# Adding the second batch's input part of layer two inside PSUM, at the tail

## The diff under test

Only two rounds of input are left in the lead, those of batch 0. For batch 1 each tile of x times `w_x` opens the accumulation in PSUM (`stop=False`) at the tail, at four places between the transposes and the sums, and the attention times `w_heads` is added behind it (`start=False`). VectorE's four additions and the copy `z` of batch 1 go. ScalarE's squares and the scaling read PSUM. The constant column for the second eps is set in PSUM by a memset of VectorE, after the batch 0 sums have left these banks. `of_input` and `z` lose their batch axis.

```diff
@@ -126,9 +126,9 @@
 SPARE_ROWS_AT = {1: 0, 5: 1}
 
 
-W_ROUNDS, INPUT_ROUNDS = 3, BATCH * TILES // 2
+W_ROUNDS, INPUT_ROUNDS = 3, TILES // 2
 ROUNDS = W_ROUNDS + INPUT_ROUNDS
-ROUNDS_AT = [-8, -7, -3, -2]
+ROUNDS_AT = [-8, -7]
 LATE_RAWS_AT = [-6, -5]
 
 
...
@@ -551,12 +551,18 @@
 
                 return pe.transpose(out, att_q[:, b, t, :, :, :].rearrange("p d k r -> p (d k r)"), ident[:, :])
 
-            def both_layers(rows, weights, out):
-
-                return pe.matmul(out, rows, weights[:, :, :].rearrange("p a d -> p (a d)"), start=True, stop=True)
+            def both_layers(rows, weights, out, start=True, stop=True):
+
+                return pe.matmul(out, rows, weights[:, :, :].rearrange("p a d -> p (a d)"), start=start, stop=stop)
 
             def of_attention(b, t, out):
-                return both_layers(att[:, b, P * t:P * t + P], w_heads, out)
+                return both_layers(att[:, b, P * t:P * t + P], w_heads, out, start=b == 0)
+
+            def of_last_input(t):
+
+                if t == 0:
+                    pe.wait_ge(last_eps_set, 1)
+                both_layers(x_all[:, 1, P * t:P * t + P], w_x, last_z[t], stop=False)
 
             def join_weights(n):
                 bank = bank_of_round(n)
...
@@ -708,20 +714,25 @@
                 whole_chunk(m, c)
 
             last = DUOS - 1
+            of_last_input(0)
             for half in range(2):
                 pe.wait_ge(last_o_read, half + 1)
                 for i in range(2):
                     t = 2 * half + i
                     mm = pe.transpose(last_turned[half][:, P * i:P * i + P], o_sum[:, last % 2, P * t:P * t + P], ident[:, :])
                 mm.then_inc(last_o_turned, 1)
+            of_last_input(1)
             for half in range(2):
                 pe.wait_ge(last_normalised, half + 1)
                 for i in range(2):
                     mm = turned_back(1, 2 * half + i, last_back[half][:, P * i:P * i + P])
                 mm.then_inc(last_att_full, 1)
-            pe.wait_ge(z_ready, 2)
+                if half == 0:
+                    of_last_input(2)
             for half in range(2):
                 pe.wait_ge(last_att_ready, half + 1)
+                if half == 1:
+                    of_last_input(3)
                 for t in (2 * half, 2 * half + 1):
                     of_attention(1, t, last_z[t]).then_inc(last_z_full, 1)
 
...
@@ -778,10 +789,10 @@
             round_read(2)
             raw_copy(1)
 
-            def sum_squares(b, t, done):
-
-                act.activation(z_squared[:, t, :], z[:, b, t, :], ACT.Square, scale=D ** -0.5,
-                               accum_out=mean_squares[:, b, t:t + 1]).then_inc(done, 1)
+            def sum_squares(t):
+
+                act.activation(z_squared[:, t, :], banks[:, t, 0:2 * D + 1], ACT.Square, scale=D ** -0.5,
+                               accum_out=mean_squares[:, 1, t:t + 1]).then_inc(last_squares_ready, 1)
 
             act.wait_ge(setup_g, SETUP_ALL)
             for at in range(-LEAD, ALL_STEPS):
...
@@ -818,13 +829,14 @@
             for half in range(2):
                 act.wait_ge(last_att_full, half + 1)
                 act.copy(att[:, 1, halves[half]], last_back[half]).then_inc(last_att_ready, 1)
+            act.wait_ge(last_eps_set, 1)
             for t in range(TILES):
-                act.wait_ge(last_z_ready, t + 1)
-                sum_squares(1, t, last_squares_ready)
+                act.wait_ge(last_z_full, t + 1)
+                sum_squares(t)
             for half in range(2):
                 t = 2 * half
                 act.wait_ge(last_rstd_ready, half + 1)
-                act.activation(y[:, 1, t, :], z[:, 1, t, 0:D], ACT.Copy, scale=rstd[:, 1, t:t + 1]).then_inc(last_even_y_ready, 1)
+                act.activation(y[:, 1, t, :], banks[:, t, 0:D], ACT.Copy, scale=rstd[:, 1, t:t + 1]).then_inc(last_even_y_ready, 1)
 
         @block.vector
         def _(dve):
...
@@ -912,12 +924,14 @@
             for half in range(2):
                 ts = slice(2 * half, 2 * half + 2)
                 dve.wait_ge(z_full, half + 1)
-                dve.tensor_tensor(z[:, 0, ts, 0:2 * D], out_banks[half].rearrange("p (t n) -> p t n", t=2),
-                                  of_input[:, 0, ts, :, :].rearrange("p t a d -> p t (a d)"), ALU.add).then_inc(z_ready, 1)
+                dve.tensor_tensor(z[:, ts, 0:2 * D], out_banks[half].rearrange("p (t n) -> p t n", t=2),
+                                  of_input[:, ts, :, :].rearrange("p t a d -> p t (a d)"), ALU.add).then_inc(z_ready, 1)
                 dve.wait_ge(z_ready, half + 1)
                 for t in (2 * half, 2 * half + 1):
-                    dve.scalar_tensor_tensor(rope_a[:, t % 2, 0:2 * D + 1], z[:, 0, t, :], 1.0 / D, z[:, 0, t, :], ALU.mult, ALU.mult,
+                    dve.scalar_tensor_tensor(rope_a[:, t % 2, 0:2 * D + 1], z[:, t, :], 1.0 / D, z[:, t, :], ALU.mult, ALU.mult,
                                              accum_out=mean_squares[:, 0, t:t + 1]).then_inc(squares_ready, 1)
+
+            dve.memset(banks[:, 0:TILES, 2 * D:2 * D + 1], EPS * D ** 0.5).then_inc(last_eps_set, 1)
 
             last = DUOS - 1
             for half in range(2):
...
@@ -925,14 +939,10 @@
                 reciprocals(by_head(last_turned[half]), last, slice(2 * half, 2 * half + 2), last_rcp_ready)
                 dve.wait_ge(last_rcp_ready, half + 1)
                 normalise(by_head(last_turned[half]), last, slice(2 * half, 2 * half + 2), last_normalised)
-            for t in range(TILES):
-                dve.wait_ge(last_z_full, t + 1)
-                dve.tensor_tensor(z[:, 1, t, 0:2 * D], last_z[t],
-                                  of_input[:, 1, t, :, :].rearrange("p a d -> p (a d)"), ALU.add).then_inc(last_z_ready, 1)
             for half in range(2):
                 t = 2 * half + 1
                 dve.wait_ge(last_rstd_ready, half + 1)
-                dve.tensor_scalar(y[:, 1, t, :], z[:, 1, t, 0:D], rstd[:, 1, t:t + 1], None, ALU.mult).then_inc(last_odd_y_ready, 1)
+                dve.tensor_scalar(y[:, 1, t, :], banks[:, t, 0:D], rstd[:, 1, t:t + 1], None, ALU.mult).then_inc(last_odd_y_ready, 1)
 
         @block.gpsimd
         def _(pool):
...
@@ -981,7 +991,7 @@
             place(pool, 1, Q_SIDE, LOW, second_by_pool)
             pool.tensor_copy(ident_b[:, :], ident[:, :]).then_inc(setup_g, 1)
             pool.memset(v_slot[:, :, :, :, :], 0.0).then_inc(setup_g, 1)
-            pool.memset(z[:, :, :, 2 * D:2 * D + 1], EPS * D ** 0.5).then_inc(setup_g, 1)
+            pool.memset(z[:, :, 2 * D:2 * D + 1], EPS * D ** 0.5).then_inc(setup_g, 1)
             pool.wait_ge(setup_g, 4)
             for n in range(V_SLOTS):
                 at = 16 * (n % 2) + HD
```

More of the change, by code:

```diff
@@ L248, in body @@
         att = sb("att", [P, BATCH, SEQ])
-        of_input = sb("of_input", [P, BATCH, TILES, 2, D])
-        z = sb("z", [P, BATCH, TILES, 2 * D + 1])
+        of_input = sb("of_input", [P, TILES, 2, D])
+        z = sb("z", [P, TILES, 2 * D + 1])
         z_squared = sb("z_squared", [P, TILES, 2 * D + 1])
@@ L321, in body @@
         last_z_full = sem("last_z_full")
-        last_z_ready = sem("last_z_ready")
+        last_eps_set = sem("last_eps_set")
         last_squares_ready = sem("last_squares_ready")
@@ L756, in round_read @@
                 act.wait_ge(w_full, n + 1)
-                b, half = divmod(n - W_ROUNDS, 2)
+                half = n - W_ROUNDS
                 dst = (wf_cen[:, :] if n == 0 else w_x[:, 0, :] if n == 1 else w_heads[:, :, :].rearrange("p a d -> p (a d)") if n == 2
-                       else of_input[:, b, 2 * half:2 * half + 2, :, :].rearrange("p t a d -> p (t a d)"))
+                       else of_input[:, 2 * half:2 * half + 2, :, :].rearrange("p t a d -> p (t a d)"))
                 act.copy(dst, bank_of_round(n)).then_inc(w_read, 1)
@@ L1029, in _ @@
             pool.wait_ge(norm, 1)
-            pool.tensor_tensor(y[:, 0, :, :], z[:, 0, :, 0:D],
+            pool.tensor_tensor(y[:, 0, :, :], z[:, :, 0:D],
                                rstd[:, 0, :].unsqueeze(2).to_broadcast([P, TILES, D]), ALU.mult).then_inc(norm, 1)
```

## The computation

```python
x = L0_attn_x                                   # (16, 512, 128) fp32
x = _layernorm(x + attention(x, wq, wk, wv, wo))  # 16 heads of 8, rotary embedding, softmax over 512 keys
x = _layernorm(x + x @ sign(weight).T)
```

## The kernel as it stood

| what | value |
|---|---|
| median of 3 runs | 123.96 us (123.26 to 124.24) |
| the profiled execution | 123.96 us, span 122.1 us on its slowest core |
| spans of the cores | 120.4 to 122.1 us |
| granted TensorE clock | 0.990 to 1.000 by core |
| busy, share of the span | TensorE 93%, VectorE 77%, ScalarE 73%, GpSimd 34% |
| end of the last probabilities times values | about 113.0 us |

### One profiled run, no edit

The page is one execution under the profiler, slowest core; times in us unless marked ns, Lnnn a source line. Parts: engine busy times, 40 slices in busy tenths (PEclk is TensorE's granted clock), DMA queues, the critical chain, the costliest instruction groups (busy, mean ns, idle before and its releaser), DMA issues.

```text
span 122.1 us, 2425 instructions; the slowest of 8 cores (120.4 to 122.1 us)
## 1 busy us (share of the span) xinstructions
PE 113.0 (93%) x870; PEld 39.1 (32%) x870; DVE 94.4 (77%) x114; ACT 89.1 (73%) x188; POOL 42.0 (34%) x116
## 2 busy tenths in 40 slices
PE   6999899999999999998999999899999789999650
PEld 2253535425322232223322223323322232332430
DVE  6328954999999999998999999999899690350360
ACT  4032552353899999998899998899999688884471
POOL 1082799989620933320302202122031111006030
PEclk9999999999999999999999999999999999999999
DMA  3860144834674674852015006005100000000202
GB/s 95 203 236 0 43 103 101 213 60 142 126 197 134 195 208 119 207 132 56 0 13 164 11 7 164 15 5 156 26 0 11 3 5 0 5 5 0 86 0 86
DMA packets 10156, 10.18 MB, mean 83 GB/s; under 512 B 2300, under 2 KB 7712, under 8 KB 10144
## 3 DMA queue, kind: packets, MB, share of 16 engines
q1 hardware_dynamic: 9552, 9.46, 29.8%
q0 software_dynamic: 256, 0.26, 0.9%
q10 hardware_dynamic: 336, 0.30, 0.7%
HBM read 4.25 MB, written 4.72 MB: 73 GB/s over the span
## 4 chain that ended last, share of the span: by engine, by line
PE 78%; ACT 13%; DMA 3%; issue 2%; DVE 1%; POOL 1%; POOLq 1%; ACTq 0%
PE banks L522 18%; PE banks L482 15%; PE banks L502 9%; ACT probs L739 8%; PE banks L556 6%; PE banks L532 6%; PE banks L593 4%; PE banks L609 3%; PE banks L604 3%; DMA qk_slot<-max_t 3%; PE banks L589 3%; PE banks L539 2%; PE banks L597 2%; PE banks L630 2%; PE banks L547 1%
## 5 line engine op out<-in xcount | busy, mean ns | idle before, releaser
L865 DVE TENSOR_REDUCE neg_max<-banks 128x2 f32<-128x1024 f32 x64 | 74.7, 1222 | 3.3 <-PE banks L502 3.0
L739 ACT ACTIVATE probs<-banks 128x512 f32<-128x512 f32 x128 | 68.4, 597 | 6.2 <-PE banks L482 4.1
L482 PE MATMUL banks<-qk_slot 64*128 64x512 bf16 x128 | 38.2, 383 | 2.1 <-ACT probs L739 1.3
L502 PE MATMUL banks<-qk_slot 64*128 64x512 bf16 x128 | 35.8, 382 | 0.0
L522 PE MATMUL banks<-probs,v_slot 128*32 128x256 f32 x400 | 31.3, 390 | 0.0
L997 POOL CAST max_parts<-neg_max 128x8 bf16<-128x8 f32 x16 | 3.0, 190 | 49.8 <-DVE neg_max L865 49.6
L482 PEld LDWEIGHTS banks<-qk_slot 64*128 64x128 bf16 x128 | 8.7, 93 | 27.8 <-ACT probs L739 19.0
L522 PEld LDWEIGHTS banks<-probs,v_slot 128*32 128x32 f32 x400 | 8.2, 108 | 17.1 <-issue 10.1
L502 PEld LDWEIGHTS banks<-qk_slot 64*128 64x128 bf16 x128 | 6.8, 93 | 3.6 <-DVE neg_max L865 2.2
L532 PE MATMUL banks<-probs,v_slot 128*32 128x512 f32 x56 | 7.0, 601 | 0.0
L593 PE MATMUL banks<-warm 128*128 128x512 bf16 x13 | 5.5, 593 | 0.9 <-POOL warm L939 0.9
(11 more groups left out here) (86 smaller groups left out, 110.3 us busy)
## 6 DMA issues: line engine op xcount, KB each, us to landing
qk_slot<-qk_scr SPq DMA_DIRECT2D x12, 256.0 KB, 3.6
qk_scr<-parts SPq DMA_DIRECT2D x4, 384.0 KB, 4.7
qk_scr<-qk_slot SPq DMA_DIRECT2D x4, 256.0 KB, 3.9
qk_scr<-parts SPq DMA_DIRECT2D x4, 256.0 KB, 4.2
x_all<-x_t SPq DMA_DIRECT2D x2, 256.0 KB, 3.8
qk_scr<-parts SPq DMA_DIRECT2D x4, 128.0 KB, 3.9
qk_slot<-parts SPq DMA_DIRECT2D x15, 32.0 KB, 1.9
qk_slot<-parts POOLq DMA_DIRECT2D x8, 32.0 KB, 1.9
```

The costliest lines, as they stand in the source:

```text
L482: pe.matmul(bank, qk_slot[rows, m, 1, u, P * c:P * c + P], qk_slot[rows, m, 0, u, :], start=True, stop=True).then_inc(t_full, 1)
L502: mm = pe.matmul(pair[:, h, :], qk_slot[rows, m, 0, u, P * c:P * c + P], qk_slot[rows, m, 1, u, :], start=True, stop=True)
L739: act.activation(probs[:, m % 2, c, u, h, :], next(shifted_banks), ACT.Exp, scale=SCALE).then_inc(p_ready, 1)
L865: dve.tensor_reduce(neg_max[:, n % 3, :, c], score_pair(step), AX.X, ALU.max, negate=True).then_inc(s_read, 1)
```

## Measured

New time over old: 1.009, so slower.

The changed kernel is slower by 0.9%: its ratio to the kernel before is 1.009, 95% interval 1.0058 to 1.0122. A second job of ten executions gave 124.72 us and a ratio of 1.0046 (1.0001 to 1.009). The profiled execution took 125.05 us, with a span of 123.2 us. The forecast was 123.9 us, no change from the 123.96 us before.

The account below looks back on a forecast made before the run. The prediction took VectorE's row maxima to bound the kernel up to the tail, a serial chain. From 123.96 us it took 0.3 us off for the lead and added 0.3 us for the tail: 123.9 us, range 123.2 to 124.8 us.

Parts of the forecast that it names:

- a small gain in the lead: Lead: VectorE's row maxima set the pace, so taking out two rounds of matmuls and two copies gives back 0.2 to 0.4 us.
- a small loss at the tail: Tail: first square starts about 0.45 us earlier, but added input matmuls make the last square start 0.2 to 0.3 us later.
- the clock stays at 1.0: Lead: TensorE's granted clock, 1.0 there so far, was assumed unchanged in the sum of 123.96 - 0.3 + 0.3 us.
- the strongest way to a slower end: Lead: TensorE gaps halve the clock for two or three steps, about 126 us; slower by over 1% was given 0.14.
- the likely case: Whole kernel: time near 123.9 us, within 1% of the kernel before, given 0.72.
- the pace of the matmuls: Tail: each pair of matmuls takes 0.49 us (1.97 us for eight instructions), so the last sum completes near 118.2 us.
- Reading PSUM costs nothing that shows: Tail: squares and scaling that read PSUM were expected to add no visible time.

## Review

### Why the prediction was wrong

The forecast was no change, 123.9 us within 123.2 to 124.8: a small gain in the lead against a small loss at the tail. The changed kernel is 0.9% slower than the one before (ratio 1.009, interval 1.0058 to 1.0122). The main cause is TensorE's clock. The two rounds were removed as work off the critical path, and they were that; but they also kept TensorE busy in two steps in which VectorE sets the pace. Without them TensorE waited 0.39 and 0.74 us, and on seven of eight cores of the profiled execution its granted clock went to 0.50 at 28.6 to 30.5 us, on the slowest core up to 36 us. With eight matmuls whose result nobody reads in the place of the rounds, and nothing else altered, the changed kernel took 123.45 us and not 124.72 us: 1.27 us, 1.0%, and no core's clock fell in the lead.

Step by step:

- **"VectorE's reductions bound the kernel there, so the rounds give back 0.2 to 0.4 us."** Right, and can be seen on the five cores whose clock did not fall, in three profiled executions without the rounds: from the first reduction to the 61st of 64 each took 73.0 us, where all eight of the kernel before took 73.3 or 73.4, 0.35 us more. Of this 0.30 us is there when the ninth reduction begins, the one that had waited 0.16 us for scores in the kernel before.
- **That the clock stays at 1.0, which the sum took for granted.** This is the step that failed. The prediction named a fall as the strongest way to a slower end, for two or three steps, at about 126 us, and left it out of the likely case. The low clock lasted 3.4 us on some cores and 6.8 us on others. Up to the 61st reduction it cost 1.0 to 1.8 us on the first and 2.6 to 2.9 us on the others, against cores at full clock: near the 1.7 and 3.4 us that half speed throughout would cost, as VectorE, which had set the pace, now waited for scores (1.04 and 0.71 us before two reductions of the slowest core). And one core is enough: the kernel is as long as its slowest of eight.
- **"The tail loses 0.2 to 0.3 us."** Wrong in sign: from the copy of the last sums to the last scaling it was 6.32 us and became 6.19. The mis-sized term is the pace of the matmuls. It was taken as 0.49 us for a tile, 1.97 us divided by four, but the first tile of such a row takes longer than the others. The rows of the kernel before show it: the first tile's sum took from 115.55 us to the addition that waited for it, at 116.26 us, 0.71 us, and from there to the end of the last sum at 115.55 + 1.97 = 117.52 us there are three tiles, 0.42 us each. In the changed kernel there is 114.51 + 1.03 - 113.91 = 1.63 us from the first square to the end of the last sum, for three tiles of attention and one of input, so near 0.41 us for each of four. The last sum was complete 4.87 us after the copy began, not 5.2, against 4.50 before; the addition of 0.43 us that went is worth more than the 0.37 us between them. The input matmuls of tile 2 did delay the end of the second transposes back, by 0.16 us (2.63 us after that copy began, against 2.47), but TensorE was still busy with tiles 0 and 1 when they were needed, so nothing waited for it.
- **"Reading PSUM costs nothing that shows."** Right. The square took 386 ns for 418, ScalarE's scaling 366 for 401, and VectorE's 350 for 286, which ran beside ScalarE's and was not the longer. The Trainium skill, "VectorE: DVE Perf Modes", section "The TRN2 errata — SBUF-src ops pay a fixed extra latency per instruction", gives ScalarE a fixed 172 cycles from PSUM against 224 from SBUF, and VectorE 120 against 58. By those figures the estimate is 43 ns less on the one at 1.2 GHz and 65 ns more on the other at 0.96 GHz; the trace agrees on VectorE, with 64 ns more, and shows somewhat less than the estimate on ScalarE, 32 to 35 ns.

Could it have been the new tail? With the two rounds and their copies put back in the lead and the new tail kept, the ratio to the kernel before was 0.9942 (0.9872 to 1.0011), so the new tail doesn't cost. With the two rounds taken out of the kernel before and its old tail in place, six of eight cores were lowered, to a mean clock of 0.964 to 0.986, just as in the changed kernel.

On the slowest cores of the two profiled executions (spans 122.1 and 123.2 us) it adds up so. Up to the 61st reduction the changed kernel lost 2.5 us (75.8 for 73.3): about 2.8 us to the clock, less the 0.35 us won in the lead. Behind that it won 0.8 us, as a wait of 0.72 us for a DMA was absent, and 0.13 us at the tail, and its first reduction began 0.5 us earlier. Neither the missing wait nor the start was in the prediction's sum, and together they hid 1.3 of the 2.8 us. The start differs from execution to execution, so that part is luck; why the wait went is open.

### What to carry to other kernels

Before taking work from an engine "that has time", ask whether that engine's clock depends on the work: on the slowest core TensorE's busy time in a stretch of 4 us went from 3.92 to 3.26 us, and the clock went to half. Where work is removed from TensorE beside a slower engine, put matmuls without a use in its place first, and compare: here eight of them gave 1.27 us. They are not free: up to the 61st reduction they took 0.16 us of the 0.35 us that the change wins at full clock. And on several cores read the clock of each one: the mean over a span hardly moves (0.966), and one unlucky core sets the time.

### What the runs showed of the hardware that was not expected

- Waits of 0.39 and 0.74 us between matmuls, with TensorE busy for 3.26 of 4 us, came ahead of a fall to 1.2 GHz. The waits alone don't decide it: core 1 of the same execution had both, was busy for 2.79 of 4 us, and kept 2.4 GHz. The Trainium skill, "TensorE: Matmul & The Clock Gate", section "A second HAM failure mode: psum-queue depth-cycling", tells of a kernel whose short idle times between groups of matmuls made the clock swing between its two levels; the trace agrees, in that no wait in the two steps was over 0.74 us.
- The same program on the same chip fell on some cores and not on others. In the three profiled executions with the gaps (the changed kernel twice, and the one with the old tail and no rounds) 19 of 24 cores fell, each of them 23.9 us after the trace's first record of the full clock, which stands at 3.8 to 6.8 us. How the work lay against that record sorts them without an exception: the five cores whose first reduction came 15.3 to 15.6 us behind it never fell, two at 15.2 us were at 0.50 for 3.4 us, nine at 14.7 to 15.1 us for 6.8 us, and eight at 14.0 to 14.5 us again for 3.4 us. No run moved the work against the record on purpose, so this is an order seen, not a cause shown.
- A core can begin late. In the profiled execution of the kernel with its gaps filled three cores began their first reduction at 22.4 to 22.5 us, with the first record of the full clock at 10.3 us and not at 4.0 to 5.9, and spanned 122.6 to 123.1 us against 120.1 to 121.2 for the others; the execution took 124.96 us, its nine fellows 123.17 to 123.69. Such a core costs about as much as one with a lowered clock, so that an execution with one would show little of a fall.
- While the clock was low the steps of the lead took 1.94 us (the fillers of core 3 began at 32.74 and 34.68 us) against 1.07 us on core 1 at full clock (31.86 and 32.93 us), though a reduction of VectorE took 1.23 us as ever.
